# Routing the first part of an expert stage inside the stage ahead of it, in a kernel of eight stages

**Profile.** The page is one execution under the profiler, slowest core; times in us unless marked ns, Lnnn a source line. Parts: engine busy times, 40 slices in busy tenths (PEclk is TensorE's granted clock), DMA queues, the critical chain, the costliest instruction groups (busy, mean ns, idle before and its releaser), DMA issues. The chain is left out here.

```text
span 2228.0 us, 28443 instructions
## 1 busy us (share of the span) xinstructions
PE 1651.1 (74%) x8402; PEld 976.7 (44%) x8402; DVE 1663.3 (75%) x3348; ACT 1060.0 (48%) x2010; POOL 1089.6 (49%) x875
## 2 busy tenths in 40 slices
PE   5637946999999986965546924887888898884692
PEld 2326931323332326953436922443444444433692
DVE  7986557888888825557766653899999999997664
ACT  4433640666666772638813613534434444431361
POOL 5545751211222005843127761667666666674776
PEclk8756976999999995977756966988997898896696
DMA  8703324333333201330003620000000000000363
GB/s 249 113 3 59 89 61 52 45 45 45 45 42 44 28 2 46 87 116 0 0 13 104 169 68 29 0 1 0 1 1 0 0 1 0 0 0 15 104 168 105
DMA packets 150618, 108.69 MB, mean 49 GB/s; under 512 B 16744, under 2 KB 141936, under 8 KB 150352
## 3 DMA queue, kind: packets, MB, share of 16 engines
q1 hardware_dynamic: 137296, 80.00, 17.9%
q0 software_dynamic: 13184, 27.06, 3.9%
HBM read 42.97 MB, written 44.38 MB: 39 GB/s over the span
## 5 line engine op out<-in xcount | busy, mean ns | idle before, releaser
L1562 POOL TENSOR_TENSOR m_hc<-m_state,bc 128x512 f32<-128x512 f32 x256 | 378.0, 1477 | 215.8 <-DVE m_state L1505 215.8
L974 DVE TENSOR_REDUCE maxima<-banks 128x1 f32<-128x512 f32 x512 | 320.1, 681 | 46.5 <-PE banks L824 45.4
L1432 ACT ACTIVATE banks<-banks,rates 128x512 f32<-128x512 f32 x256 | 168.7, 661 | 341.7 <-PE banks L1278 341.1
L932 ACT ACTIVATE h_p<-banks 128x512 f32<-128x512 f32 x512 | 274.2, 597 | 112.8 <-PE banks L832 111.4
L1505 DVE TENSOR_TENSOR_SCAN m_state<-banks,m_drive 128x512 f32<-128x512 f32 x256 | 309.8, 1211 | 22.1 <-ACT banks L1432 20.4
L332 ACT ACTIVATE hid<-banks,slot 128x128 f32<-128x128 f32 x708 | 211.5, 367 | 122.5 <-PE banks L288 122.2
L824 PE MATMUL banks<-ks,qs 128*128 128x512 bf16 x512 | 204.9, 403 | 41.0 <-DMA qs<-nothing 22.2
L288 PE MATMUL banks<-xt,slot 128*128 128x128 f32 x1416 | 213.1, 287 | 23.0 <-DVE slot L463 15.0
L296 PE MATMUL banks<-slot,hid 128*128 128x128 f32 x1416 | 202.3, 278 | 0.0
L288 PEld LDWEIGHTS banks<-xt,slot 128*128 128x128 f32 x1416 | 185.1, 198 | 32.6 <-issue 28.2
L832 PE MATMUL banks<-qs,ks 128*128 128x512 bf16 x512 | 190.5, 381 | 4.3 <-ACT h_p L932 2.5
(11 more groups left out here) (260 smaller groups left out, 3212.1 us busy)
## 6 DMA issues: line engine op xcount, KB each, us to landing
xg<-sorted_x SPq DMA_DIRECT2D x38, 256.0 KB
sorted_y<-ys SPq DMA_DIRECT2D x38, 256.0 KB
qs<-part SPq DMA_DIRECT2D x144, 64.0 KB
ks<-part SPq DMA_DIRECT2D x144, 64.0 KB
sorted_x<-zeros SPq DMA_DIRECT2D x3, 1984.0 KB, 15.6
xg<-rows SPq DMA_DIRECT2D x20, 258.0 KB
t1w<-in_t1w SPq DMA_DIRECT2D x16, 256.0 KB, 6.1
yg<-home SPq DMA_DIRECT2D x16, 256.0 KB
```

Of the source, the lines that this page charges most:

```text
L932: act.activation(f.p[:, slot % 2, j, :], m.bank[5 + item % SHIFTED_BANKS][:, :], ACT.Exp, scale=1.0 / math.sqrt(HD)).then_inc(f.exps, 1)
L974: dve.reduce_max(f.maxima[:, tile, head:head + 1], m.bank[bank][:, :], AX_X).then_inc(f.ring_read, 1)
L1432: act.activation(m.bank[2 + n % 2][:, :], m.bank[2 + n % 2][:, :], ACT.Exp, scale=f.rates[:, col:col + 1]).then_inc(f.decays, 1)
L1562: pool.tensor_tensor(f.hc[:, n % 8, :], f.state[:, n % 4, :], f.bc[:, now[1] % 2, 1, :], ALU.mult).then_inc(f.weighed, 1)
```

**Timings so far.**

| | us |
|---|---|
| median of 3 runs | 2233.13 |
| lowest, highest run | 2229.16, 2233.18 |
| the profiled execution: its time, its span | 2230.0, 2228.0 |

**Reference program.**

```
x = x + rwkv(ln(x))
x = x + ffn0(ln(x))        # 8 experts, each token goes to its best one; hidden size 512, gelu
x = x + attention(ln(x))   # 16 heads of 8 channels, softmax
x = x + ffn0(ln(x))        # the same weights again
x = x + laplace(ln(x))     # causal attention with an erf in place of the softmax
x = x + ffn1(ln(x))        # 8 experts, each token goes to its best two; hidden size 256, relu
x = x + mamba(ln(x))       # state-space scan, 16 states
x = x + ffn1(ln(x))        # the same weights again
```

```
ffn0:  logits = x @ Wr + br;  gate = softmax(logits)[argmax]
       out = gate * (gelu(x @ W1[e] + b1[e]) @ W2[e] + b2[e])
ffn1:  p = softmax(x @ gate); two largest, their p scaled to a sum of 1
       out = sum over the two of p_e * (relu(x @ W1[e] + b1[e]) @ W2[e] + b2[e])
```

**Modification.** It concerns the three expert stages that follow attention, Laplace attention and the state-space stage (`f.early`); the expert stage after RWKV keeps its order and its parts (3, 5).

- Part 0 of each of the three stages is routed and its scatter started in the last rounds of the stage ahead: `front_vector`, `front_tensor`, `front_scalar` and `front_inverses` are advanced from those rounds at given slots. POOL, when its work in the stage ahead is done, signals the end of the stage first and then does part 0's scatter (part 0's buffers have room of their own that outlives the stage). The 3096-word gap in the attention stage's memory goes.
- In the best-one stage the parts become (4, 4) batches. The stage fills the first four slots, then normalises and routes part 1. PE does part 1's ranks at group 2, and DVE's whole `route` of part 1 stands ahead of keep(0).
- In the best-two stages part 1 is routed at the start of the stage ahead of the first group, and the last part's routing is spread between groups 0 and 8 (`Spread`): normalising at groups 0 to 2, transposes and logits at 3 to 6, `choose` at 5, `gates` at 6, ranks and `places` at 8. On POOL the order in the stage is the power for the last part, the scatters of parts 1 and 2, the gathers.
- Transposes of tokens and of sorted chunks share PSUM bank 0 in these stages, and logits and ranks share bank 1; so a transpose waits until the one before it was copied out. Transposed tokens and chunks are kept in the other stages' buffers `m.xn` and `m.xt`.
- Each part has buffers of its own. Two constant masks are made at the kernel's start in place of four; the unchanged expert stage makes its own two at its start. The fill of two attention buffers at that stage's end (`heads_fill`) waits for the last keep, where it waited for the last second layer.

```diff
-PARTS = {1: (3, 5), 2: (2, 3, 3)}
+PARTS = {1: (4, 4), 2: (2, 3, 3)}
+FIRST_PARTS = (3, 5)
...
+class Spread:
+    def __init__(self, part):
+        start, n = SPREAD_FROM, len(part.batches)
+        self.normalise = {start + k: k for k in range(n)}
+        self.tokens = {start + 3 + k: i for k, i in enumerate(part.batches)}
+        self.logits = {g + 1: i for g, i in self.tokens.items()}
+        self.choose, self.gates, self.exps = start + n + 2, start + n + 3, start + n + 4
+        self.ranks = self.places = start + n + 6
...
+def front_tensor(pe, m, f, tokens_at, ranks_at):
+    part = f.parts[0]
+    for k, i in enumerate(part.batches):
+        yield tokens_at[k]
+        if i == 0:
+            f.arrive(pe)
+        turn_tokens(pe, m, f, 0, i)
+        if k:
+            logits(pe, m, f, 0, i - 1)
+    yield tokens_at[len(part.batches)]
+    logits(pe, m, f, 0, part.batches[-1])
+    yield ranks_at
+    ranks(pe, m, f, 0)
...
+def front_vector(dve, m, f, at):
+    f.tally = Tally(dve, f.steps, f.base.steps)
+    yield at[0]
+    part_statistics(dve, m, f, f.parts[0])
+    if f.top == 2:
+        part_statistics(dve, m, f, f.parts[1])
+    yield at[1]
+    normalise_part(dve, m, f, 0)
+    yield at[2]
+    f.arrive(dve)
+    choose(dve, m, f, 0)
+    yield at[3]
+    gates(dve, m, f, 0)
+    yield at[4]
+    places(dve, m, f, 0)
...
@@ sorted_tensor, the loop over the groups @@
     for g, (c, t) in enumerate(f.groups):
+        if f.spread:
+            if g in f.spread.tokens:
+                turn_tokens(pe, m, f, last, f.spread.tokens[g])
+            if g in f.spread.logits:
+                logits(pe, m, f, last, f.spread.logits[g])
+            if g == f.spread.ranks:
+                ranks(pe, m, f, last)
+        if f.late_ranks and g == RANKS_AT:
+            ranks(pe, m, f, last)
...
@@ sorted_vector @@
+    if f.early:
+        if K == 2:
+            normalise_part(dve, m, f, 1)
+        for g in range(4):
+            fill_slot(g, expert_of(g))
+        part_statistics(dve, m, f, f.parts[last])
+        if K == 1:
+            normalise_part(dve, m, f, 1)
+        route(1)
...
     for g in range(len(f.groups)):
+        if f.spread:
+            if g in f.spread.normalise:
+                normalise_part(dve, m, f, last, f.spread.normalise[g])
+            if g == f.spread.choose:
+                choose(dve, m, f, last)
+            if g == f.spread.gates:
+                gates(dve, m, f, last)
+            if g == f.spread.places:
+                places(dve, m, f, last)
         more = g + 4 < len(f.groups)
...
@@ sorted_pool @@
+    if f.early:
+        inverse_deviations(pool, m, f, last)
+        for p in range(1, last + 1):
+            scatter(pool, f, p)
...
@@ heads_tensor, heads_scalar, heads_vector: last round, end of each slot @@
+    front = Beside(front_tensor(pe, m, f.ahead, (4, 5, 6, 7, 8), 11))
+    front = Beside(front_scalar(act, m, f.ahead, (4, 5, 6, 7), 10))
+    front = Beside(front_vector(dve, m, f.ahead, (0, 2, 9, 11, 11)))
+            if former and not now:
+                front.until(slot)
@@ laplace_*: 0 at the end of the third round from the end, 1 and 2 in the next, 3 in the last @@
+    front = Beside(front_tensor(pe, m, f.ahead, (0, 0, 0), 1))
+    front = Beside(front_scalar(act, m, f.ahead, (0, 0), 1))
+    front = Beside(front_vector(dve, m, f.ahead, (0, 1, 2, 2, 3)))
@@ mamba_*: last round, after group n (NG is 32) @@
+    front = Beside(front_tensor(pe, m, f.ahead, (NG + 9, NG + 9, NG + 10), NG + 20))
+    front = Beside(front_scalar(act, m, f.ahead, (NG + 9, NG + 9), NG + 20))
+    front = Beside(front_vector(dve, m, f.ahead, (NG, NG + 6, NG + 20, NG + 20, NG + 20)))
...
@@ gpsimd, end of a stage @@
-                between(pool, n)
+                if n + 1 < len(stages) and stages[n + 1] in (TOP1, TOP2) and f.ahead.early:
+                    pool.drain().then_inc(s.stage, 1)
+                    f.ahead.arrive(pool)
+                    scatter(pool, f.ahead, 0)
+                    pool.wait_ge(s.stage, 4 * (n + 1))
+                else:
+                    between(pool, n)
```

More of the change, by code:

```diff
@@ L216 @@
 STEPS = {(1, 2): 42, (2, 3): 107}
-CONSTANTS = 7
-HEADS_GAP = 3096
+CONSTANTS = 5
 SLOT_RING = 5
@@ new lines, in turn, with turn_tokens @@
+def turn(pe, m, f, i, sources, banks):
+    if i >= 2 or banks[0] == banks[1] and i:
+        pe.wait_ge(f.turn_kept, f.base.turn_kept + i - int(banks[0] != banks[1]))
+    for t, source in enumerate(sources):
+        last = pe.transpose(m.bank[banks[i % 2]][:, t * P:(t + 1) * P], source, m.ident[:, :])
+    last.then_inc(f.turned, 1)
+def turn_tokens(pe, m, f, p, i):
+    part = f.parts[p]
+    n = (i - part.first) * TILES
+    pe.wait_ge(f.normed, f.base.normed + 4 * (i + 1))
+    turn(pe, m, f, f.token_turn[i], [part.xn[:, n + t, 0:P] for t in range(TILES)], part.banks)
@@ L1231, in body @@
             dve.tensor_scalar(size, size, TINY, 8.0, ALU.max, ALU.min).then_inc(f.sizes, 1)
+        if now and not new:
+            front.until(0)
+        if late and not now:
+            front.until(2)
+        if done and not late:
+            front.until(3)
     rounds(dve, body, 4)
@@ L1363, in body @@
                 result(former, None)
+            if former and not now:
+                front.until(NG + n)
     pe.wait_ge(f.chosen, 1)
@@ new lines, in experts_plan @@
+            if f.early:
+                f.parts[0].banks = FRONT_BANKS[stages[n - 1]]
+            f.late_ranks = f.early and top == 1
+            f.spread = Spread(f.parts[-1]) if f.early and top == 2 else None
+            f.ahead_parts = range(1, 2) if f.early else range(len(f.parts))
+            f.token_turn, f.chunk_turn = turns(f)
+            f.gate, f.index, f.owner, deviations_of, buffers_of = fronts[top]
+            if f.early:
+                f.parts[0].deviations, f.parts[0].buffers = deviations_of, buffers_of
+                f.parts[0].use()
@@ L1899, in experts_plan @@
-                f.small, f.dest = tile(f"small{n}", [P, 3, EXPERTS]), tile(f"dest{n}", [P, most_lanes])
+                for p, part in enumerate(f.parts):
+                    part.mask = m.masks[part.lanes] if f.early else tile(f"{n}_mask{p}", [P, EXPERTS * part.lanes])[:, :]
+                    if f.early and p == 0:
+                        continue
+                    if top == 2 and p == 1:
+                        part.deviations = deviations[top]
+                    else:
+                        part.deviations = part.deviation_tiles(tile, f"{n}_{p}")
+                    part.buffers = part.allocate(tile, f"{n}_{p}", f.row)
+                    part.use()
```

469 lines of the change are left out of this document (284 added, 185 removed).

**Outcome.** Faster: a run takes 1.2% less time than it did.

| | kernel before | changed kernel | ratio, 95% interval |
|---|---|---|---|
| median, us | 2233.15 | 2205.01 (2204.78 to 2209.45, 4 runs) | 0.9877, 0.9852 to 0.9902 |
| measured again beside the last experiments, us | 2234.63 | 2211.26 (2209.46 to 2212.57, 4 runs) | 0.9893, 0.9876 to 0.9910 |
| profiled execution, span, us | 2228.0 | 2202.9 | |

The forecast was 2210 us, 2196 to 2224, and faster with a chance of 0.92. The profiled execution is 25.1 us shorter, against 22.7 in the sum.

What follows compares the result with a forecast made beforehand. The prediction took the groups, with POOL's queue nearly as long, to bound best-two stages, and groups the best-one stage. Terms of 1.0 - 11 - 11.4 - 1.3 = -22.7 us gave 2207.3; plus 3.1 for the median, 2210, range 2196 to 2224.

Steps and rivals of the forecast that it cites:

- the sum: Whole kernel: four terms, 1.0 - 11 - 11.4 - 1.3 = -22.7 us on the profiled execution's 2230.0, giving 2207.3.
- Unchanged stage: Expert stage that keeps its order: mask fills, a wait at its end and masks saved at kernel start, together +1.0 us.
- Attention's seam: Attention into the best-one stage: first group at 865.2 against 878.41, a longer last round; sum -11 us.
- attention's last round: Attention's last round, beside part 0's routing: taken to grow by 4.5 us.
- Laplace's seam: Laplace into the first best-two stage: scatter 0 12.8 us earlier, gather 2 at 1286.0 against 1297.44, -11.4 us.
- a hold-up: Best-two stage's groups: routing the last part between them holds PE up by at least 12 us, taken as 20.
- two waits: PE waits for DVE near groups 8 and 12 of the best-two stages, 11 us together; a sign to look for.
- Gather 1: POOL's gather of part 1 in the best-two stages: expected without its 4 us wait, as a sign.
- State space's seam: State space into the last stage: statistics overrun DVE's gap by 3.3 us, one chain behind; -1.3 us.
- The inserted routing: Rival, best-two stages: it hides better, 12 us instead of 20, POOL's queue binds; -33 us in all, 2200; chance 0.22.
- Attention's round: Rival, attention's last round: it pays more, +9 us, so -6 in place of -11, 2215; chance 0.10.
- The half clock: Rival, best-two stages: PE stays at half clock through the routed groups, hold-up over 30 us, slower; chance 0.08.

Runs made afterwards that it cites:

- e12: Changed kernel with parts of 3 and 5 batches, as before, in the best-one stage behind attention; ratio 0.9933 to the kernel before.
- e9: Changed kernel, unedited, measured again beside the last experiments; 2211.26 us, ratio 0.9893 to the kernel before.
- e5: Changed kernel with ranks and places of the best-two stages' last part at group 13 instead of 9; ratio 0.9948 to the kernel before.
- e4: Changed kernel with the last part of both best-two stages routed ahead of the first group, not between groups; ratio 0.9861 to the kernel before.
- e7: Changed kernel with the best-two stages' last part normalised before group 0, tokens at groups 0 to 2, ranks at 8; ratio 0.9934 to the kernel before.
- e8: Changed kernel with last parts routed ahead of the groups, part 1's power after 12 scatters and its ranks before group 0 (best-one stage); 2192.2 us.
- e11: e8 with, in the state-space stage's last round, part 1's statistics behind part 0's normalising as well; 2192.8 us, ratio 0.9810 to the kernel before.
- e1: Changed kernel with the expert stage behind attention back in its old order and old parts of 3 and 5 batches; 2221.0 us, ratio 0.9936.
- e6: Changed kernel with part 1's statistics ahead of the slots and its power after 12 of part 0's 16 scatters (best-one stage); ratio 0.9877.
- e10: Changed kernel with part 1's statistics behind part 0's normalising in the state-space stage's last round; ratio 0.9871 to the kernel before.

**Why the prediction came out right, step by step.**

**Unchanged stage, +1.0.** Its last group goes home at 303.21, before at 303.50: -0.3. The fills cost nothing that can be seen; in the experiments this time lies between 303.1 and 306.6 in the same code.

**Attention's seam, -11: stretch B says -11.1.** Its steps hold: from the reciprocal at the end of the round before to its own last one, attention's last round took 44.5 us on DVE (792.53 to 837.03) and 41.4 before (789.86 to 831.26), +3.1 where I took 4.5; scatter 0 came at 828.39, which is 825.7 when the 2.7 us are taken off by which the round began late, against 827; the power ended at 851.7 (849.0 by the same clock), against 850.8, where the prediction's own terms add up to 850.2; PE's wait at its first unfilled slot is 1.99 us, against 2. The first group is thus 1.3 us sooner than forecast. There are two things that the sum did not see. It let the stage end with its groups; before, POOL did wait for them at the end, but in the changed kernel it has no wait over 0.4 us from part 1's first scatter (874.22) to the last group sent home (965.74), 2.4 us behind the last keep. POOL's last wait before, and then DVE's last keep in the changed kernel:

```profile
972.93 0.95 POOL L559 DMA_INDIRECT home<-ys,home  x1 [0.75 <-DVE ys L475]
```
```profile
963.33 0.29 DVE L617 TENSOR_TENSOR ys<-banks,slot 128x128 f32<-128x128 f32 x1 [0.60 <-PE banks L358]
```

From `h_less` the last keep came 12.4 us sooner and the last send 11.1, so POOL's queue had become the limit. That the sum still met 11 is in part luck. And this gain needs the equal parts: e12.

**Laplace's seam, -11.4: stretch C says -11.4.** On the clock of the kernel before (10.3 us added to the times shown) scatter 0 is at 1141.5, forecast 1141.7 (its index was there 1.0 us before the forecast, and the scatter began 1.1 us behind it, for a cause that the trace does not name); scatter 1 at 1165.9, forecast 1165.3; the first group at 1170.4, forecast 1169; the last keep ends at 1283.5, forecast 1283.2; the third gather at 1286.0, forecast 1286.0. The first layers run from 1160.10 to 1271.41, 111.3 us, and before from 1200.39 to 1292.86, 92.5 us: a hold-up of 18.8 us, forecast 20, with two waits of 9.6 us together, forecast some 11. POOL and the groups reach the third gather within a microsecond of each other, as the sum had them at 1285.0 (its terms add up to 1284.7) and 1286.0: here POOL comes to it without a wait, in e9 it waits 1.16 us there for a store. e5 shows that POOL binds when the index is later; e4, which moves both forward, gains. Gather 1 still waits, 1.64 us, where the prediction named no wait as a sign.

**State space's seam, -1.3: stretch D says -3.8, and this is the term that was mis-sized.** y is late by 2.8 us against the last `m_hc` (6.7 us behind it, before 3.9), forecast 3.3. But from the output's last matmuls to the logits it took 3.7 us (2004.52 to 2008.22), not the 5.4 that I took for the tokens. I had priced them from routing stretches, where the granted clock is 0.52. PE's timeline of the kernel before:

```profile
2031.60 3.45 PE L270 MATMUL banks<-t2wr,xt 128*128 128x8 f32 x16
```

The 16 logits of part 0 took 3.45 us there, at 0.50; now they follow sixteen matmuls of the output, the clock is 1.00 and they take 1.95. Scatter 0 came 4.9 us sooner relative to the last `m_hc` (26.6 for 31.6), forecast 3.1.

**The rivals.** The inserted routing did not hide better (18.8 and 19.2 us in the two stages). Attention's round did not pay more. The half clock did not stay: the changed kernel runs three first layers ahead of the first inserted transpose, and the clock is 1.00 from 1164 on. e7, which lacks them, shows a mild form of the rival.

The terms as measured, -0.3 - 11.1 - 11.4 - 3.8 = -26.6, with +1.5 from the stretches between them, make the 25.1 us. The median lies 5.4 us below the sum's 2210.4: 2.5 us by these terms, and 2.9 because the median came out 0.2 us above the profiled execution's 2204.8 and not the 3.1 that was added. What the prediction left out is that the change holds two parts that work against it, the spread and the power behind scatter 0. Without them e8 is 13.2 us shorter in the three stretches, up to 1.4 of it by the ranks at group 0; e11, with the later statistics too, 14.7.

**What to carry to other kernels.**

Starting an inner loop sooner is worth only what its last consumer's queue gains: work out for both the loop and the queue behind it when they end, and count what inserted work costs inside the loop against what it saves ahead of it (here 19 against 15 us). Where an engine's in-order queue is long, a short instruction that another engine waits for belongs inside it, not behind it (5.4 us here). Price moved matmuls by the clock of the place to which they move (1.95 in place of 3.45 us), and try a run of dense groups ahead of whatever is inserted: with it the clock rose here; in e7, without it, five first layers ran at the half clock.

**What the runs showed that was not expected.**

Executions differ by several microseconds in stretches that no edit touches, and not in one place. From the last group of the unchanged expert stage sent home to attention's third `h_less` it takes 139.0 us before and 141.9 after, but 139.2 again in e12 and between 141.4 and 143.9 in the other kernels, none of which differs in that code. The clock is the first suspect. At attention's start PE idles for 20 to 23 us and then begins the same series of matmuls; the table by stretch has, before and after:

```profile
345.00:360.00 15.00, 11.36 (x36) 3.81 (x34) 12.52 (x21) 0.60 (x1) 0.00 (x0) 0.91 0.51 67
```
```profile
345.00:360.00 15.00, 13.16 (x32) 4.85 (x32) 12.73 (x21) 0.60 (x1) 0.00 (x0) 0.61 0.54 67
```

The granted clock is 0.91 in the one and 0.61 in the other, on the same series: it rose some 5 us later in the second (the 512-column scores last 0.39 us from 349.5 on and from 354.7 on). But this does not account for the time: e12 has 0.61 in these 15 us too and takes 139.2 us, e9 has 0.87 and takes 142.3.

The state-space rounds, from the gather ahead of them to the last `m_hc`, took between 685.8 and 692.7 us. The three executions above 691 (e1, e6, e10) have PE in work there for 564.4 to 567.8 us at a mean granted clock of 0.85 to 0.86, the others for 556.4 to 560.3 at 0.86 to 0.87, so there the clock goes with the time. What decides when it rises, and what makes attention's stretch differ, stays open.
